# The last 26 expert tiles of a decoder layer: 8 one by one and 9 pairs with a split first product

### Which function is being tuned?

```python
D_MODEL, D_FF, N_EXPERTS, TOP_K = (256, 1024, 8, 2)
gate_logits = xs @ Wg
weights, sel = jax.lax.top_k(gate_logits, TOP_K)
weights = jax.nn.softmax(weights, axis=1)
h = jax.nn.relu(jnp.einsum('td,edf->etf', xs, W1) + b1[:, None, :])
out_e = jnp.einsum('etf,efd->etd', h, W2) + b2[:, None, :]
picked = out_e[sel, tok[:, None]]
out = jnp.einsum('tk,tkd->td', weights, picked)
```

### What does the change do?

The 39 tile slots become 21 singles (13 early ones and 8, one for the odd tile that each expert may have) and 9 pairs, two tiles of the same expert. The singles are computed as before. A pair loads W1 once, in two halves of 512 KB, and both halves are split on the core: ScalarE rounds to fp32r, VectorE makes the rest. The 256 turned rows of the pair are split the same way. The first product is then, for each of 8 blocks of the hidden layer, three fp32r terms of two matmuls with 256 columns. The hidden layer is processed half by half, and the second product of a pair is accumulated over the two halves. All steps are unrolled, with an order of their own for each engine. The first of a pair's two scatters waits until the pair before has landed, and the second no longer waits for the first, as two tiles of one expert share no token. The tables that say which tile lies in which slot are made in VectorE's steps 7, 8, 9 and 10, ahead of the split of the hidden layer for three of the four parts and with a final one in step 10, where they were made in step 10 alone.

```diff
-            pipeline(eng, MAX_TILES, MOE_LAG, lambda it: experts(core, name, eng, it), first=UNROLLED)
+            EXPERTS[name](core, eng)
...
-LAST = MAX_TILES + 1 - FIRST
+LAST = MAX_TILES - FIRST
+ODD = NE
+SINGLES = FIRST + ODD
+PAIR_SLOTS = (LAST - ODD + 1) // 2
+UNIT = FT // 2
...
+        if n == 7:
+            pairs_of_experts(core, name, eng)
+        elif n == 8:
+            singles_of_experts(core, name, eng)
+        elif n == 9:
+            last_numbers(core, name, eng, slice(0, ODD), core.singles_to, core.singles_at, core.own_tiles)
+        elif n == 10:
+            last_numbers(core, name, eng, slice(ODD, LAST), core.pairs_to, core.taken, core.singles_at)
+        elif n == 11:
+            routing_index(core, name, eng, 1)
         at(2, ex_hidden)
...
-        if n == 11:
-            routing_index(core, name, eng, 1)
         at(3, ex_out)
...
         elif n == 10:
-            last_tiles(core, name, eng)
+            last_tables(core, name, eng)
...
+def experts_tensor(core, eng):
+    singles(core, "tensor", eng, range(SINGLES + 1))
+    last_single(core, "tensor", eng, ex_hidden)
+    pair_rows_tensor(core, eng, 0)
+    ex_out(core, "tensor", eng, tile(SINGLES - 2))
+    for q in range(PAIR_SLOTS):
+        pair_hidden_tensor(core, eng, q, 0)
+        if q == 0:
+            last_single(core, "tensor", eng, ex_out)
+        else:
+            pair_out_tensor(core, eng, q - 1, 1)
+        pair_hidden_tensor(core, eng, q, 1)
+        if q + 1 < PAIR_SLOTS:
+            pair_rows_tensor(core, eng, q + 1)
+        pair_out_tensor(core, eng, q, 0)
+    pair_out_tensor(core, eng, PAIR_SLOTS - 1, 1)
...
+def experts_scalar(core, eng):
...
+    for q in range(PAIR_SLOTS):
+        pair_round_scalar(core, eng, q, 1)
+        pair_relu_scalar(core, eng, q, 0, 0)
+        pair_high_scalar(core, eng, q, 0, 0)
+        pair_relu_scalar(core, eng, q, 0, 1)
+        pair_high_scalar(core, eng, q, 0, 1)
+        if q + 1 < PAIR_SLOTS:
+            pair_round_scalar(core, eng, q + 1, 0)
+        pair_relu_scalar(core, eng, q, 1, 0)
+        pair_high_scalar(core, eng, q, 1, 0)
+        pair_relu_scalar(core, eng, q, 1, 1)
+        if q + 1 < PAIR_SLOTS:
+            pair_rows_scalar(core, eng, q + 1)
+        pair_high_scalar(core, eng, q, 1, 1)
...
+def experts_vector(core, eng):
...
+    for q in range(PAIR_SLOTS):
+        pair_rest_vector(core, eng, q, 1)
+        pair_low_vector(core, eng, q, 0)
+        if q == 0:
+            last_single(core, "vector", eng, ex_out)
+        else:
+            pair_out_vector(core, eng, q - 1)
+        if q + 1 < PAIR_SLOTS:
+            pair_bias_vector(core, eng, q + 1)
+            pair_rest_vector(core, eng, q + 1, 0)
+            pair_rows_vector(core, eng, q + 1)
+        pair_low_vector(core, eng, q, 1)
+    pair_out_vector(core, eng, PAIR_SLOTS - 1)
...
+def pair_load(core, eng, q, half):
+
+    core.m["hid"].wait(eng, unit(q, half).back(2))
+    x = pair_expert(core, eng, q)
+    rows = core.t["L0_ffn_W1"].rearrange("e (k p) n -> p e k n", p=P)
+    cols = half_columns(half)
+    core.w1_in.at(eng.dma_start(core.w1_now[1][:, :, cols].rearrange("p (e k) n -> p e k n", e=1),
+                                rows[:, bass.ds(x * -1 + (NE - 1), 1), :, cols]), unit(q, half))
...
+def pair_scatter(core, eng, q, j):
+
+    b = unit(q, j)
+    core.rows_out.wait(eng, b.back(2))
...
+    core.m["y"].wait(eng, b)
+    if j == 0:
+        core.rows_out.wait(eng, b.back(1))
...
+def pair_round_scalar(core, eng, q, half):
+
+    core.w1_in.wait(eng, unit(q, half))
+    if q == 0:
+        core.m["hid"].wait(eng, tile(SINGLES - 1), half)
+    else:
+        core.m["hid"].wait(eng, unit(q - 1, half))
+    cols = half_columns(half)
+    eng.activation(core.w1_hi[:, :, cols], core.w1_now[1][:, :, cols], ACT.Copy).then_inc(core.split["hi"], 1)
...
+def pair_rest_vector(core, eng, q, half):
+    eng.wait_ge(core.split["hi"], NE + 2 * q + half + 1)
+    cols = half_columns(half)
+    eng.tensor_tensor(core.w1_lo[:, :, cols], core.w1_now[1][:, :, cols],
+                      core.w1_hi[:, :, cols].bitcast(F32), ALU.subtract).then_inc(core.split["lo"], 1)
...
+def pair_hidden_tensor(core, eng, q, half):
+    u = unit(q, half)
+    bank = core.pair[u.p]
+    if half == 0:
+        core.m["slots_t"].wait(eng, pair_step(q))
+    eng.wait_ge(core.split["hi"], NE + 2 * q + half + 1)
+    for f in range(UNIT):
+        if f % 2 == 0:
+            core.m["h"].wait(eng, u.back(2), f // 2)
+        col = (half * UNIT + f) * P
+        out, cols = bank[:, f * 2 * P:(f + 1) * 2 * P], slice(col, col + P)
+        products(eng, out, [(core.w1_hi[:, k, cols], core.x_hi[:, k, :]) for k in range(KT)], start=True)
+        if f == 0:
+            eng.wait_ge(core.split["lo"], NE + 2 * q + half + 1)
+        products(eng, out, [(core.w1_lo[:, k, cols], core.x_hi[:, k, :]) for k in range(KT)])
+        if f == 0 and half == 0:
+            eng.wait_ge(core.x_rest, q + 1)
+        mm = products(eng, out, [(core.w1_hi[:, k, cols], core.x_lo[:, k, :]) for k in range(KT)], stop=True)
+        if f % 2 == 1:
+            core.m["hid"].at(mm)
...
+def pair_relu_scalar(core, eng, q, half, part):
...
+    for f in (2 * part, 2 * part + 1):
+        g = half * UNIT + f
+        act = eng.activation(hid[:, f, :], bank[:, f * 2 * P:(f + 1) * 2 * P], ACT.Relu, bias=bias[:, g:g + 1])
+    core.m["h"].at(act)
...
+def pair_out_tensor(core, eng, q, half):
+    u, x = unit(q, half), pair_expert(core, eng, q)
+    hi, lo = (unit_rows(w[u.p][:, :, :]) for w in (core.hid_hi, core.hid_lo))
+    core.m["hid_hi"].wait(eng, u)
+    for j in range(2):
+        b = unit(q, j)
+        ps = core.psum[1 + b.p]
+        if half == 0:
+            core.m["y"].wait(eng, b.back(2), 0)
+        for term, (left, part) in enumerate(((hi, 0), (hi, 1), (lo, 0))):
+            if term == 2 and j == 0:
+                core.m["hid_lo"].wait(eng, u)
+            for f in range(UNIT):
+                at = part * FT * D + (half * UNIT + f) * D
+                mm = eng.matmul(ps[:, 0:D], left[:, f, j * P:(j + 1) * P],
+                                core.experts_w[:, bass.ds(x * PLACE + at, D)],
+                                start=half == 0 and term == 0 and f == 0,
+                                stop=half == 1 and term == 2 and f == UNIT - 1, skip_group_check=True)
+        if half == 1:
+            core.m["out"].at(mm)
```

More of the change, by code:

```diff
@@ L69 @@
 LAST_BATCH = Step((NB - 1) // 2, (NB - 1) % 2)
[L72 to L81, removed]
 def wait_count(eng, sem, count, apart):
@@ L426, in plan_late_experts @@
     w1_odd = sb("w1_now1", [KT, FF])
+    core.cursor = start
+    core.w1_lo = sb("w1_lo", [KT, FF], F32R)
     core.hid_lo = [sb(f"hid_lo{i}", [FT, P], F32R) for i in range(2)]
@@ L429, in plan_late_experts @@
     core.w1_now = [sb("w1_now0", [KT, FF]), w1_odd]
+    core.cursor = core.x2_at
+    core.w1_hi = sb("w1_hi", [KT, FF], F32R)
     core.hid = sb("hid", [FT, P])
     assert core.cursor <= core.x2_at + EARLY_BATCHES * KT * D * 4
+    core.cursor = core.x2_at + EARLY_BATCHES * KT * D * 4
+    core.x_lo = sb("x_lo", [KT, 2 * P], F32R)
+    assert core.cursor <= core.x2_at + TT * D * 4
     core.cursor = start
@@ L481, in make_events @@
     core.w2_in = [sem(core, f"w2_in{i}") for i in range(2)]
-    core.w2 = {n: sem(core, "w2_" + n) for n in "hi lo".split()}
+    core.split = {n: sem(core, "expert_weights_" + n) for n in "hi lo".split()}
+    core.x_rest = sem(core, "x_rest_done")
     core.w1_in = dma_event(core, "w1_in")
@@ L2060, in filler_columns, with shares @@
     settle(core, name, e)
+def shares(core, name, e, dst, upto):
+    link(core, name, e.tensor_copy(dst[:, 0:1], upto[:, 0:1]))
+    link(core, name, e.tensor_tensor(dst[:, 1:], upto[:, 1:], upto[:, 0:NE - 1], ALU.subtract))
+    settle(core, name, e)
 def first_tiles(core, name, e):
@@ L2074, in first_tiles, with pairs_of_experts @@
-    tile_numbers(core, name, e, core.taken_to, FIRST)
+    tile_numbers(core, name, e, core.taken_to, slice(0, FIRST), NE - 1)
     link(core, name, e.tensor_tensor(core.col_f[:, 0:FIRST], core.col_f[:, 0:FIRST], core.iota_f[:, 0:FIRST], ALU.add))
+    settle(core, name, e)
     tile_tables(core, name, e, 0, FIRST)
-def last_tiles(core, name, e):
-    link(core, name, e.tensor_tensor(core.tiles_of[0][:, :], core.own_tiles[:, :], core.taken[:, :], ALU.subtract))
-    link(core, name, e.tensor_tensor(core.jump[:, 0:NE - 1], core.taken[:, 1:], core.own_tiles[:, 0:NE - 1], ALU.subtract))
+def pairs_of_experts(core, name, e):
+    link(core, name, e.tensor_tensor(core.alone[:, :], core.own_tiles[:, :], core.taken[:, :], ALU.subtract))
+    settle(core, name, e)
+    link(core, name, e.scalar_tensor_tensor(out=core.cmp_count[:, :, 0:NE], in0=bc(core.alone[:, :], [P, NE, NE], 2),
+                                      scalar=0.5, in1=bc(core.iota_f[:, 1:NE + 1], [P, NE, NE], 1),
+                                      op0=ALU.mult, op1=ALU.is_ge))
```

(171 more changed lines are left out.)

59 lines of the change are left out of this document (41 added, 18 removed).

### What does the profiler show before the change?

The page is one execution under the profiler, slowest core; times in us unless marked ns, Lnnn a source line. Parts: engine busy times, 40 slices in busy tenths (PEclk is TensorE's granted clock), DMA queues, the critical chain, the costliest instruction groups (busy, mean ns, idle before and its releaser), DMA issues.

```text
span 615.7 us, 16538 instructions
## 1 busy us (share of the span) xinstructions
PE 554.7 (90%) x5587; PEld 483.8 (79%) x5588; DVE 358.9 (58%) x841; ACT 329.3 (53%) x726; POOL 234.9 (38%) x301
## 2 busy tenths in 40 slices
PE   3865989999999999978976899999999999999991
PEld 3854767777777777644555899999999999999991
DVE  4665776868686877767567886573233233233231
ACT  4550357574656656514733944555655655655650
POOL 6352131323231412100525554426446555455432
PEclk9897999999999999986975999999999999999997
DMA  7666644453618070840456856657667767667741
GB/s 219 164 87 132 74 65 60 68 91 54 105 42 117 22 137 5 129 147 20 150 180 230 266 163 174 179 170 232 191 175 230 193 175 220 202 177 220 199 94 19
DMA packets 56172, 85.90 MB, mean 140 GB/s; under 512 B 6704, under 2 KB 44880, under 8 KB 56112
## 3 DMA queue, kind: packets, MB, share of 16 engines
q1 hardware_dynamic: 46848, 73.98, 46.9%
q0 software_dynamic: 7872, 10.33, 9.0%
q10 hardware_dynamic: 1392, 0.79, 0.5%
HBM read 62.44 MB, written 9.31 MB: 117 GB/s over the span
## 4 chain that ended last, share of the span: by engine, by line
PE 77%; DVE 8%; ACT 5%; DMA 3%; issue 3%; SPq 1%; POOL 1%; POOLq 0%; ACTq 0%; DVEq 0%
PE pair L2453 21%; PE bank L2493 17%; PE bank L1296 16%; PE bank L1702 4%; PE pair L1557 4%; PE pair L1667 4%; DVE row_max L1610 2%; PE pair L1598 2%; PE bank L2417 2%; PE bank L1252 1%; DMA exp_ring<-L_attn_Wo 1%; PE bank L1797 1%; DMA q_stack<-cq_lo 1%; ACT prob L1478 1%; ACT p_hi L1481 1%
## 5 line engine op out<-in xcount | busy, mean ns | idle before, releaser
L2453 PE MATMUL pair<-slots_t,w_now 128*128 128x128 f32 x1248 | 146.6, 276 | 0.0
L2453 PEld LDWEIGHTS pair<-slots_t,w_now 128*128 128x128 f32 x1248 | 143.4, 193 | 0.0
L2463 ACT ACTIVATE hid<-pair,b_tile 128x128 f32<-128x128 f32 x312 | 88.6, 367 | 53.7 <-PE pair L2453 53.7
L2473 DVE TENSOR_TENSOR hid_lo<-hid,hid_hi 128x1024 fp32r<-128x1024 f32 x39 | 47.8, 1227 | 104.4 <-ACT hid_hi L2470 104.4
L2406 POOL DMA_INDIRECT out<-y,scatter_now x39 | 63.0, 1614 | 111.1 <-DMA out<-y,scatter_now 70.4
L1610 DVE TENSOR_REDUCE row_max<-pair 128x4 f32<-128x1024 f32 x64 | 78.0, 1222 | 24.4 <-PE pair L1598 24.3
L2493 PE MATMUL bank<-experts_w,hid_hi 128*128 x624 | 82.5, 284 | 0.0
L1684 ACT ACTIVATE exp_ring<-pair 128x1024 f32<-128x1024 f32 x64 | 64.9, 1027 | 23.7 <-PE pair L1667 20.9
L2493 PEld LDWEIGHTS bank<-experts_w,hid_hi 128*128 128x128 f32 x624 | 75.7, 188 | 0.0
L2391 POOL DMA_INDIRECT slots_in<-xn_rows,gather_now x39 | 43.6, 1118 | 25.9 <-POOL gather_now L2388 15.5
L2470 ACT ACTIVATE hid_hi<-hid 128x512 fp32r<-128x512 f32 x78 | 49.3, 632 | 4.7
(11 more groups left out here) (318 smaller groups left out, 1046.3 us busy)
## 6 DMA issues: line engine op xcount, KB each, us to landing
w_now<-L_ffn_W SPq DMA_DIRECT2D x39, 1024.0 KB, 5.0
experts_w<-L_ffn_W SPq DMA_DIRECT2D x8, 1024.0 KB, 7.7
k_stack<-ck_hi SPq DMA_DIRECT2D x32, 128.0 KB, 4.3
q_stack<-cq_hi SPq DMA_DIRECT2D x32, 128.0 KB, 4.3
ctx_in<-ctx SPq DMA_DIRECT2D x8, 256.0 KB, 2.8
k_stack<-ck_lo SPq DMA_DIRECT2D x16, 128.0 KB, 5.3
q_stack<-cq_lo SPq DMA_DIRECT2D x16, 128.0 KB, 4.9
out<-x SPq DMA_DIRECT2D x7, 256.0 KB, 5.3
```

Of the source, the lines that this page charges most:

```text
L2453: mm = eng.matmul(banks[half][:, f * P:(f + 1) * P], core.w1_now[b.p][:, c, start:start + P], core.slots_t[b.p][:, c, :], start=c == 0, st ...
L2463: act = eng.activation(core.hid[:, g, :], banks[half][:, f * P:(f + 1) * P], ACT.Relu, bias=core.b1_tile[b.p][:, g:g + 1])
L2473: core.m["hid_lo"].at(eng.tensor_tensor(core.hid_lo[b.p][:, :, :], core.hid[:, :, :], core.hid_hi[b.p][:, :, :].bitcast(F32), ALU.subtract))
```

### How long did it take before?

| what | value |
|---|---|
| time, median of 3 runs | 616.42 us (613.39 to 618.71) |
| profiled execution: its own time, its span | 617.46 us, 615.7 us |
| PE busy, share of the span | 90% |
| DVE, ACT, POOL busy, share of the span | 53%, 58%, 38% |
| 340 to 360 us: PE busy, granted clock | 18.36 us of 20.00, 1.00 |
| 420 to 440 us: PE busy, granted clock, DMA share | 20.00 us of 20.00, 1.00, 0.67 |
| 500 to 520 us: PE busy, DVE, ACT, POOL | 20.00, 6.57, 11.74, 10.73 us of 20.00 |
| 600 to 616 us: PE busy | 3.12 us of 16.00 |
| first and last matmul of the experts' first product | 335.0 and 597.2 us |
| first product (L2453), second (L2493, two groups), PE busy | 146.6; 82.5 and 42.9 us |

### Did it help?

Run time went down by 1.4%.

| | before | changed |
|---|---|---|
| time, median (range) | 615.84 us (613.39 to 618.71, 4 runs) | 606.91 us (606.64 to 613.74, 4 runs) |
| ratio, 95% interval | | 0.986 [0.9819, 0.9901] |
| span of the profiled execution | 615.7 us | 605.1 us |
| PE busy | 554.7 us (90%) | 541.3 us (89%) |
| DVE, ACT, POOL busy | 358.9, 329.3, 234.9 us | 385.7, 332.0, 241.6 us |

The kernel got faster by 8.9 us, 1.4%. That is about two thirds of the gain of 13.5 us that was forecast. DVE's 358.9 us and ACT's 329.3 us before are 58% and 53% of the span; the table ahead of the prediction has these two the wrong way round.

What follows compares the result with a forecast made beforehand. The prediction took TensorE to bound the kernel where the change acts, so the distance between matmuls counts. Its sum was 616.4 - 13.7 (pairs) - 1.3 (tail) + 1.5 (transition, short waits) = 602.9 us, range 598.5 to 609.

Steps and rivals of the forecast that it cites:

- the price of the first product: TensorE, pairs: two float32 first products (7.14 us) become 48 fp32r matmuls (5.62 us), saving 1.52 us a pair, 13.7 for nine.
- the allowance of 1.5 us for the transition and for short waits: Change from singles to pairs and short waits for roundings: 1.5 us added to the forecast time.
- the time between the issue of a W1 half and its use by TensorE: W1 loads of pairs: about 8 us from issue to use, while a half should land within 5.0 us.
- Its load of work: ScalarE, each pair: ReLUs and roundings estimated at 9 us, upper bound 11.6, against 11.5 us of TensorE.
- the strongest way to the other side: ScalarE, waiting for a late W1 half ahead of the ReLUs, holds TensorE 2.5 us a pair; with delaying table steps, 624 us.
- The tail: After the last matmul: with scatters side by side, the last goes some 2.5 us later instead of 3.85, saving 1.3 us.
- The table steps: VectorE: the table steps fall where it has idle time and are given no cost.

### Why was the prediction right, and where its sum was off by 4 us?

The prediction was a faster kernel at 602.9 us, in a range of 598.5 to 609. The measured median was 606.91 us against 615.84 before. The direction and the range held; the gain was 8.9 us, not 13.5. (The forecast started from 616.4 us, 0.6 more than the median before.)

**The main cause of the gain is the price of the first product, and it was right.** The prediction said that a pair's first product falls from 7.14 us (two float32 products of 128 columns) to 5.62 us (48 fp32r matmuls of 256 columns at 117 ns) and that all of the 1.52 us is on the path, since TensorE has no gap there. The trace after has 118 ns a matmul, and an undisturbed pair takes 11.70 us where two singles took 13.20: 1.50 us. With the pairs kept and their product in float32, a matmul of 256 columns took 0.43 us and a pair 12.96 us, and the kernel stood at 0.9955 of the time before (the change as made: 0.985 on the same chip). So the format makes 1.26 of the 1.50 us, and fewer loads of W1 to the array or from memory add 0.24 us. The Trainium skill says in "FP8 and Floating Point Precision", section "TensorE Precision Notes", that true FP32 takes four passes through the array. The trace agrees in kind: 0.43 us for a float32 matmul of 256 columns against 0.118 us for an fp32r one, a ratio of 3.7. The three fp32r terms, 0.354 us together, are cheaper than the float32 matmul by nearly a fifth.

**The step that failed is the allowance of 1.5 us for the transition and for short waits.** The stalls came to some 4.4 us: 3.1 us in the eight distances between pairs, nearly all of it in four of them (12.2 to 12.7 us instead of 11.7), and 1.3 us in the last pair. With 0.6 us lost at the 19th single, some 5.0 us stand against the 1.5. The prediction set the time between the issue of a W1 half and its use by TensorE, about 8 us, against a landing in at most 5.0. Both sizes were right: halves landed in 4.0 us in the median, and one issued at 507.00 us was used by TensorE at 515.28, 8.3 us later. But the first user is ScalarE, which must round the half, and in its fixed order the rounding stands ahead of both ReLU steps of the next hidden half and of the rounding of the next rows. ScalarE came to that half 1.8 us after its issue and stood until 511.56; it reached the rows at 514.64, and TensorE waited 0.38 us for them and another 0.18 us for VectorE's rest of the rows behind it. ScalarE waited 31.9 us in all at 16 of the 18 roundings. Its load of work was forecast well: 8.1 us a pair, measured without late halves (65.2 us busy of 94.5), against the estimate of 9, in a pair of 11.7 us (the prediction had 11.5). The prediction named this very thing as the strongest way to the other side, at 2.5 us a pair; it was real, at 0.5 us a pair.

**The load was late because it had to wait for TensorE, and that is shown.** The rest of W1 is written over the loaded W1, so a half can be loaded only when TensorE has finished with its predecessor. With a buffer of its own for the loaded W1 and the load issued as soon as the two splits had read it, ScalarE's wait fell from 34.1 to 3.7 us, every pair came 11.7 us after the one before, and the time was 606.3 us against 611.0 for the changed kernel on the same chip (ratios to the kernel before 0.9765 [0.9725, 0.9804] and 0.9848 [0.9801, 0.9894], which barely touch). The same buffer with the load at the old moment gave the wait back (35.0 us) and a ratio of 0.9869. Moving the roundings behind the first ReLU, with the late load, took away ScalarE's wait (0.4 us) but left 2.3 of the 3.1 to 4.8 us of stalls, now mostly at the rest of the rows: VectorE stood 28.5 us for the later roundings instead of 13.0. So a new place in the order gives back a part and, by the trace, costs something itself on VectorE, which no run isolates. With W1 in time and the order as it was, ScalarE's and VectorE's work fits.

**The tail was forecast 1.3 us shorter and came 0.4 us longer.** The step was that side by side the last scatter goes 2.5 us after the last matmul. It went 4.2 us after it, because both scatters of the pair before had to land first, and the stalls of the last pair had pushed these close to the end. With the early load it went 2.67 us after the last matmul, and the end of the span came 1.2 us sooner than in the kernel before: the forecast, once the stalls are gone. With the scatters one behind the other the end was 16.7 us behind the last matmul instead of 12.7, so the step is worth 4.0 us there. The median time was 2.4 us longer, but the intervals of the two ratios overlap (0.9882 [0.9832, 0.9932] and 0.9848 [0.9801, 0.9894]).

**The table steps cost nothing, as forecast.** Tiles 7 to 10, beside which they run, begin 7.13 us apart in both traces (380.72 to 387.85 us before, 378.25 to 385.38 after), though VectorE is busy for 16.59 us of 20 from 380 to 400 us instead of 13.37. This was read from the traces and no run tested it alone.

Added up from the two traces: 13.5 us of cheaper products, less 4.4 us of stalls, 0.6 us at the 19th single, whose W1 landed late, and 0.4 us in the tail is 8.1 us; the medians differ by 8.9 and, on the other chip, by 8.0. The sum for the case without late halves, 13.5 + 1.2 - 0.6 = 14.1 us, is 1.5 us above what the kernel with the early load gained, 12.6 us.

What stays open: with the scatters one behind the other the eight distances between pairs came to 1.4 us above eight times 11.7, with the roundings waiting as long as ever (31.9 us), where the changed kernel had 3.1 and 4.8. The landing times do not show a difference in the median (3.9 us), and with one profiled execution of that kernel it can't be told from what differs between executions.

### What carries over to other kernels?

When a change puts a preparing step (a rounding, a cast) between a load and the matmuls, take the time from the load's issue to that step in its engine's order, not to the matmul: an engine that stands there in a fixed order passes the wait on to whatever stands behind it, though it has time to spare on average. Look also at which reader frees the buffer; here the result written in place bound a 4 us load to TensorE's progress, and 8 KB per partition of spent routing tables set it free, for a gain of 4.6 us. And price a change of number format by the distance of matmuls of the same form in the trace: that term was right to 2%.

### What did the runs show of the hardware?

A float32 matmul of 256 columns took 0.43 us and two of 128 columns 0.446, so the float32 product goes nearly by its columns; half as many matmuls and weight loads saved 3%. An fp32r matmul of 256 columns took 0.117 to 0.118 us with its weight load beside it. A ReLU of 128x256 from PSUM on ScalarE took 0.41 us in a row (two in 0.82), against 0.28 for 128x128 (four in 1.12): twice the columns cost half as much again. Two scatters of 128 rows side by side were issued 2.25 us apart, and 4.78 us apart where the second waited for the first to land.
